# Late weight chunks split one slot later, turns one chunk later, row turns spread anew, two late orders changed

## The chip, the cores and the metric

One core of one Trainium2 chip. The metric is the device time of one execution in microseconds, the median of three runs.

## The reference

A graph of 1250 nodes with 1024 features (ten tiles of 128 rows) passes through one layer. `xn` is the normalised `x`.

```
x = x + gnn(xn) + mix(xn)
gnn: h = sigmoid(xn @ wenc.T + benc); agg = segment_sum((h @ conv)[src] * w, dst)
     hout = agg + h @ lin.T;          result hout @ wdec.T + bdec
mix: Q, K, V = ln(xn @ W + b); phi_Q = tanh(Q @ Wfq + bfq) + 1; phi_K = tanh(K @ Wfk + bfk) + 1
     scores of the mean Q against K -> softmax; KV = (phi_K * score).T @ V
     a = ln(phi_Q @ KV / (phi_Q @ Ksum)); result a + gelu(a @ W1 + b1) @ W2 + b2 + xn
x = x + ffn(ln(x)): router softmax, top 256 tokens for each of 8 experts,
     relu(tokens @ w1 + b1) @ w2 + b2, times the gate, added back by token
```

## The kernel before

It is written engine by engine, with an explicit order on each of the five engines and semaphores between them. Every float32 product is three passes of TensorE: each operand is split in a high part (a cast on ScalarE) and a low part (a subtraction on VectorE for weights, on GpSimd for `x`), and high*high, high*low and low*high are added up in PSUM.

**Stages in order.** The start turns the encoder weight (`wenc_high`/`wenc_low`) and normalises the ten tiles (`norm_x`). The main loop `main(n)` has 40 steps: the passes Q, K, FK and V (`PASSES`) of ten tiles each, NS = 40 and V0 = 30. A step multiplies one tile by the eight weight chunks of its pass, `k` = 0 to 7, 6 products of 512 columns for each chunk. Between chunks TensorE does smaller work: `turn(n-1)` transposes the normalised tile of the step before (passes Q and K), `visit(v)` adds the rows of a group of edges, and in steps 10 to 17 `turn_wdec` turns a piece of the decoder weight after chunk 6.

**The row chain of a step.** When a step's sum is done, VectorE adds the bias (`step_sum`), ScalarE squares, VectorE makes the reciprocal root and the tile `zn` (`step_norm`, L1177 to L1182), and TensorE turns it (L2228). After a visit TensorE's accumulator is copied, ScalarE makes the high parts of the next visit's five rows (`rows_high`), VectorE the low parts (`rows_low`, L1091), and GpSimd issues five indirect loads (L757) and then the low part of the next x tile (`split_low`, L746).

**Chunks.** Weights live in a ring of twelve slots. `slot_of_load(c)` says in which step SyncE loads chunk c into one of two staging buffers `wraw`, `slot_of_chunk(c)` in which step ScalarE casts it (`w_high`, L1741) and VectorE subtracts (`w_low`, L1006). A load waits for the split of the chunk two before it. Chunks 0 to 3 of the next pass are split in steps 1, 3, 5 and 7 of a pass, 4 to 7 all in its last step:

```
            return T * p + (2 * k + 1 if k < KD // 2 else T - 1)
```

**The pairs.** After the main loop come NQ = 5 pairs of tiles of the pass FQ (`fq_pair(i)`, L2471 to L2473), 24 products of 256 columns for each of eight sub-steps `n`. Pairs 0 and 4 go chunk by chunk (`by_k`), 1 to 3 output by output. The first 24 products of pair 0 need the sum of step 38 alone, the rest that of step 39. After sub-step 6 of pair 0 come the `left_visits`: edges that the groups left over, a loop that runs once here, a chain of GpSimd, VectorE, a small load of `left_d`, a gather of rows, one product (L2296), a copy and an add into `hout_d`. GpSimd starts it after the low parts of the second pair (`split_low`, L743), and SyncE loads `gain_v` and the first rows of `hout` after it (`left_done`). `turn_hout(t)` (L2287) turns tile t of `hout`: three in each of pairs 1, 2 and 3, at sub-steps 0, 3 and 6, and the last in pair 4.

**The tail.** Twelve chunks more, C0 = 40 to 51 (W1, W2, then four of `wdecT`), go through the same staging (`tail_high` L1947, `tail_low` L1327); those of the last pair reuse slots that TensorE frees chunk by chunk. `fin_step(t, u)` then does for each tile: the product with W1 (L2421), `attention(t+1)` (L2381), the turn of the GELU (L2430), the decoder product in two halves (L2442), the turn of the normalised result, and the product with W2 (L2457) with `turn_a(t+1)` (L2393) in it. Its counterpart on VectorE adds `b1` (L1434), makes the attention norm, subtracts, adds and normalises. At the end the router picks tokens, GpSimd gathers 128 rows twice for each expert, and `turn_tokens(e, h)` (L2577) turns them into the accumulator `tp`, which ScalarE and VectorE read as high and low part (L2060, L1617) before the next turn may use it.

Of the kernel before, what the change touches and what calls it, by code (L numbers as in the profile page):

```python
# [17 lines left out]
def build(nc, x, src, dst, edge_weight, wenc, benc, wdec, bdec, conv_w, lin_w,  # L18
# [42 lines left out]
    with ExitStack() as ctx:  # L61
# [203 lines left out]

        def list_acc(e):
            return tp[:, 512:520] if e == 1 else tp[:, 0:8]
# [73 lines left out]

        def kind_of(n):
            return PASSES[min(n // T, NP - 1)][0]
# [8 lines left out]
        def slot_of_chunk(c):  # L352
# [4 lines left out]
            return T * p + (2 * k + 1 if k < KD // 2 else T - 1)  # L357
# [89 lines left out]
        def _(sp):  # L447
# [11 lines left out]
            def load_chunk(c):  # L459
                p, k = divmod(c, KD)  # L460
                if c < 2:
                    sp.wait_ge(w_split, 4 + c + 1)
                else:
                    sp.wait_ge(w_split, UH + c - 1)
                to = wraw[:, c % 2, :]
# [118 lines left out]
            for i in range(NQ - 1):  # L584
                if i > 0:
                    load_hout(3 * i - 3)
# [5 lines left out]
                if i == 0:  # L592
                    sp.wait_ge(acc_read, NS)
                    sp.dma_start(beta_v, betav.partition_broadcast(P)).then_inc(gv_loaded, 16)
                    sp.wait_ge(left_done, 1)
                    sp.dma_start(gain_v, gv.partition_broadcast(P)).then_inc(gv_loaded, 16)
                else:
                    load_hout(3 * i - 2)
                if i == 1:
                    sp.wait_ge(kv_done, T)  # L600
                    load_row(bsum, b2)
                    load_row(xf, bdec)
                if i == 2:
# [4 lines left out]
                if i > 0:  # L608
                    load_hout(3 * i - 1)
# [12 lines left out]

            sp.wait_ge(x_lo, NS + T - 1)
# [10 lines left out]
            for c in (7, 8, 9):  # L634
# [3 lines left out]
            for c in (10, 11):  # L638
                load_chunk(KD * NP + c)
            sp.wait_ge(w_split, UH + NCH)  # L640
            load_x(0, 0)

            def fin_step(t, u):
# [9 lines left out]
                if not is_last(t, T):  # L653
                    if not (isinstance(t, int) and t == 0):
                        store_x2(t - 1)
                    load_x(t + 1, 1 - u)
# [228 lines left out]
        def _(dve):  # L885
# [232 lines left out]
            norm_x(1)  # L1118
            wenc_low(2)
            wenc_low(3)  # L1120
            x_low(1)
# [157 lines left out]
            for n in range(NS + 1):  # L1279
# [18 lines left out]
                if n == V0:  # L1298
                    softmax_part(2)
                for c in range(KD, KD * NP):  # L1300
                    if slot_of_chunk(c) == n:
                        w_low(c)
                if n > 0 and kind_of(q) in TURNS:
# [19 lines left out]
            def tail_low(c):  # L1323
# [3 lines left out]
                dve.tensor_tensor(slot_lo(s, r=r), wraw[0:r, c % 2, :], slot_hi(s, r=r).bitcast(F32), ALU.subtract).then_inc(  # L1327
# [44 lines left out]
            def attention_norm(t, between=None):  # L1372
# [24 lines left out]
                if isinstance(t, int) and t == 0:  # L1397
                    dve.wait_ge(row_loaded, 16 * NROW)
# [64 lines left out]
            def pair(i):  # L1463
# [9 lines left out]
                if i == NQ - 1:  # L1473
# [1183 lines left out]
```

## Time and profile before

| what | value |
|---|---|
| runs | 1418.71 us median of 3 (1417.29 to 1419.86) |
| the profiled execution | 1418.71 us, its span 1417.0 us |
| TensorE's mean granted clock | 0.958 of full speed |
| TensorE busy | 92% of the span |
| VectorE, ScalarE, GpSimd busy | 59%, 42%, 32% |

The span runs from the first to the last instruction of the core. Times in all views count from its start. In a timeline row the idle time before an instruction and what ended it stand in square brackets.

### The profile page before, as it was taken

How to read it: one execution, taken by the hardware profiler on the slowest of the kernel's cores; microseconds unless marked ns; L12 is line 12 of the kernel's file. 1: busy time of each engine (PE TensorE's matmuls, PEld its weight loads, DVE VectorE, ACT ScalarE, POOL GpSimd, SP SyncE). 2: the span in 40 equal slices, each digit the busy share in tenths (PEclk: the TensorE clock that was granted, in tenths of full speed). 3: DMA queues.
4: the chain of work that ended last, by engine and by line, in shares of the span. 5: the costliest groups of instructions: out<-in, count | busy, mean ns of one | idle time of the engine just before them, and what ended most of it. 6: DMA issues, size and time to landing. Idle time of an engine off the chain costs nothing. (4 is left out here: it accounts for less than half of the span.)

```text
span 1417.0 us, 19527 instructions
## 1 busy us (share of the span) xinstructions
PE 1305.9 (92%) x7151; PEld 1128.9 (80%) x7151; DVE 834.1 (59%) x1784; ACT 600.5 (42%) x909; POOL 449.2 (32%) x344
## 2 busy tenths in 40 slices
PE   4999989999999999999998799899999737999996
PEld 3788777778888888888887799788888626989985
DVE  4775488766665454465535223676777466676662
ACT  2433355556665554463432323433233222555562
POOL 1000265645654566575432112021121101121121
PEclk9999999999999999999999899999999955999998
DMA  7443467777886766777633664432322115789893
GB/s 196 178 149 129 152 209 199 196 205 234 230 238 197 212 186 190 192 242 178 193 114 127 210 205 140 140 119 82 132 84 98 54 62 192 211 258 257 237 273 58
DMA packets 85008, 246.45 MB, mean 174 GB/s; under 512 B 16716, under 2 KB 31403, under 8 KB 84925
## 3 DMA queue, kind: packets, MB, share of 16 engines
q1 hardware_dynamic: 46588, 138.31, 30.2%
q0 software_dynamic: 20912, 69.79, 21.0%
q10 hardware_dynamic: 17424, 37.25, 7.1%
q8 instruction: 51, 0.84, 0.2%
q14 instruction: 33, 0.26, 0.1%
HBM read 181.38 MB, written 63.93 MB: 173 GB/s over the span
## 5 line engine op out<-in xcount | busy, mean ns | idle before, releaser
L2342 PE MATMUL acc<-W,xh_all 128*128 128x512 f32 x640 | 255.0, 398 | 0.0
L2343 PE MATMUL acc<-W,xh_all 128*128 128x512 f32 x640 | 250.2, 391 | 0.0
L757 POOL DMA_INDIRECT W<-h_d,edge_cols x170 | 169.6, 998 | 175.2 <-PE mB L2242 132.0
L2345 PE MATMUL acc<-W,xl_all 128*128 128x512 f32 x640 | 197.9, 391 | 0.0
L1091 DVE SCALAR_TENSOR_TENSOR W<-W,edge_cols 128x500 fp32r<-128x500 f32 x170 | 114.2, 735 | 109.7 <-ACT W L1842 109.6
L746 POOL TENSOR_TENSOR xl_all<-raw,xh_all 128x1024 fp32r<-128x1024 f32 x40 | 96.1, 2402 | 215.7 <-ACT xh_all L1778 215.0
L1842 ACT ACTIVATE W<-W,edge_cols 128x500 fp32r<-128x500 f32 x170 | 106.5, 703 | 120.2 <-PE mB L2242 115.3
L2345 PEld LDWEIGHTS acc<-W,xl_all 128*128 128x128 f32 x640 | 120.4, 188 | 26.0
L2342 PEld LDWEIGHTS acc<-W,xh_all 128*128 128x128 f32 x640 | 120.5, 188 | 24.2 <-issue 0.5
L2343 PEld LDWEIGHTS acc<-W,xh_all 128*128 128x128 f32 x640 | 120.7, 189 | 23.8
L2587 PE MATMUL acc<-xh_all,W 128*128 128x256 f32 x256 | 74.8, 292 | 2.4 <-DVE xl_all L1617 2.4
L1006 DVE TENSOR_TENSOR W<-wraw,W 128x1024 fp32r<-128x1024 f32 x40 | 57.9, 1459 | 31.4 <-ACT W L1741 31.3
L2588 PE MATMUL acc<-xh_all,W 128*128 128x256 f32 x256 | 74.2, 290 | 0.0
L2589 PE MATMUL acc<-xl_all,W 128*128 128x256 f32 x256 | 74.1, 290 | 0.0
L1778 ACT CAST xh_all<-raw 128x1024 fp32r<-128x1024 f32 x40 | 42.1, 1053 | 58.1 <-PE acc L2345 52.9
L855 POOL DMA_INDIRECT raw<-xf_d,kv_sb x16 | 15.7, 984 | 156.0 <-PE tp L2577 83.5
L2471 PE MATMUL acc<-W 128*128 128x256 f32 x192 | 56.2, 293 | 5.9 <-DVE za L1165 5.9
L767 POOL DMA_INDIRECT hout_d<-kv_sb,row_i x34 | 58.9, 1732 | 5.7 <-issue 5.5
L866 POOL DMA_INDIRECT out_dram<-ot,kv_sb x16 | 26.6, 1662 | 99.9 <-DMA out_dram<-ot,kv_sb 69.7
L1741 ACT CAST W<-wraw 128x1024 fp32r<-128x1024 f32 x40 | 41.2, 1042 | 40.2 <-DMA wraw<-in_L_mix_Wfq_dram 9.9
L820 POOL CAST xh_all<-raw 125x512 fp32r<-125x512 f32 x10 | 6.1, 610 | 159.9 <-PE acc L2459 157.1
L2472 PE MATMUL acc<-W 128*128 128x256 f32 x192 | 55.1, 287 | 0.0
(425 smaller groups left out, 3317.1 us busy)
## 6 DMA issues: line engine op xcount, KB each, us to landing
wraw<-in_L_ffn_w_dram SPq DMA_DIRECT2D x32, 512.0 KB
raw<-xT_d SPq DMA_DIRECT2D x30, 512.0 KB, 5.0
za<-in_L_ffn_w_dram SPq DMA_DIRECT2D x16, 512.0 KB
zn<-in_L_ffn_w_dram SPq DMA_DIRECT2D x16, 512.0 KB
xT_d<-ot ACTq DMA_DIRECT2D x10, 512.0 KB, 2.6
qT_d<-ot ACTq DMA_DIRECT2D x10, 512.0 KB, 5.3
kT_d<-ot ACTq DMA_DIRECT2D x10, 512.0 KB, 4.2
raw<-kT_d SPq DMA_DIRECT2D x10, 512.0 KB, 4.7
```

The costliest lines, as they stand in the source:

```text
L746: nc.gpsimd.tensor_tensor(xl[n % 2], raw[:, n % 2, :], xh[n % 2].bitcast(F32), ALU.subtract).then_inc(x_lo, 1)
L757: nc.gpsimd.indirect_dma_start(rows_at(v, k).bitcast(F32), None, h2_d[:, :], bass.IndirectOffsetOnAxis(ap=src_t[:, c:c + 1].bitcast(U32), ...
L767: nc.gpsimd.indirect_dma_start(hout_d[:, :], bass.IndirectOffsetOnAxis(ap=row_i[:, v:v + 1].bitcast(U32), axis=0), agg_out[v % 2], None, c ...
L1006: dve.tensor_tensor(slot_lo(s), wraw[:, c % 2, :], slot_hi(s).bitcast(F32), ALU.subtract).then_inc(w_split, 1)
L1091: dve.scalar_tensor_tensor(rows_at(v, k), rows_at(v, k).bitcast(F32), w_t[:, c:c + 1], rows_hi_at(k).bitcast(F32), ALU.mult, ALU.subtract) ...
L1842: act.activation(rows_hi_at(k), rows_at(v, k).bitcast(F32), ACT.Copy, scale=w_t[:, c:c + 1]).then_inc(row_hi, 1)
L2342: pe.matmul(to, xh[u][:, xk], slot_hi(s, 512 * h, 512 * h + 512), start=k == 0, stop=False)
L2343: pe.matmul(to, xh[u][:, xk], slot_lo(s, 512 * h, 512 * h + 512), start=False, stop=False)
L2345: last = pe.matmul(to, xl[u][:, xk], slot_hi(s, 512 * h, 512 * h + 512), start=False, stop=k == KD - 1)
L2587: pe.matmul(to, slot_hi(s, w, w + P), xh_all[:, xk], start=k == 0, stop=False)
L2588: pe.matmul(to, slot_lo(s, w, w + P), xh_all[:, xk], start=False, stop=False)
L2589: last = pe.matmul(to, slot_hi(s, w, w + P), xl_all[:, xk], start=False, stop=k == KD - 1)
```

## The change

1. `slot_of_chunk`: chunks 6 and 7 of a pass are split in the first step of their own pass, no longer in the last step of the pass before. In step 30 VectorE's third part of the softmax comes after them.
2. In `main`, the turn comes after chunk 4 (was 3) and the visit after chunk 5 (was 4).
3. At the start VectorE does `wenc_low(2)` and `wenc_low(3)` ahead of `norm_x(1)`.
4. Pair 1 turns no tile of `hout` at sub-step 0; all turns move one place on, and pair 4 has two. On SyncE the x tiles of pair 2 and chunks 42 and 43 are loaded ahead of the wait for the left edges, no longer behind it.
5. Last pair: chunk 47 and its subtraction come earlier, chunks 49 and 50 after the tanh; chunk 50 is staged in `xf`, so that `x` of tile 0 can be loaded earlier.
6. Last tile: the GELU's turn comes between the two halves of the decoder product.
7. The second half of expert 0's tokens is turned into `acc[1]`, not `tp`.

```diff
@@ slot_of_chunk
-            return T * p + (2 * k + 1 if k < KD // 2 else T - 1)
+            return T * p + (2 * k + 1 if k < KD // 2 else T - 1 if k < KD - 2 else T)
@@ chunk staging
+        def staged(c):
+            return xf if c == NCH - 2 else wraw[:, c % 2, :]
...
+                elif c == NCH - 2:
+                    sp.wait_ge(bsum_ready, 1)
+                    sp.wait_ge(w_hi, UH + c - 1)
@@ SyncE, the pairs
-                if i > 0:
-                    load_hout(3 * i - 3)
+                if i > 1:
+                    load_hout(3 * i - 4)
...
+                if i == 1:
                     sp.wait_ge(left_done, 1)
                     sp.dma_start(gain_v, gv.partition_broadcast(P)).then_inc(gv_loaded, 16)
-                else:
-                    load_hout(3 * i - 2)
-                if i == 1:
+                    load_hout(0)
+                    load_hout(1)
@@ SyncE, the tail
-            for c in (7, 8, 9):
+            for c in (7, 8, 9, 10):
                 load_chunk(KD * NP + c)
             sp.wait_ge(side_stored, 16 * (KD + T))
             sp.dma_start(b1_row, b1.partition_broadcast(P)).then_inc(b1_loaded, 16)
-            for c in (10, 11):
-                load_chunk(KD * NP + c)
-            sp.wait_ge(w_split, UH + NCH)
+            sp.wait_ge(w_split, UH + NCH - 3)
             load_x(0, 0)
+            load_chunk(NCH - 1)
@@ VectorE, the start
-            norm_x(1)
             wenc_low(2)
             wenc_low(3)
+            norm_x(1)
@@ VectorE, the tail
+                    tail_low(KD * NP + 7)
...
-                    for c in (7, 8):
-                        tail_low(KD * NP + c)
+                    tail_low(KD * NP + 8)
                     a_low(0)
-                    for c in (9, 10):
-                        tail_low(KD * NP + c)
...
-                    tail_low(KD * NP + 11)
+                    for c in (9, 10, 11):
+                        tail_low(KD * NP + c)
@@ TensorE, main
-                    if k == 3 and n > 0 and kind_of(n - 1) in TURNS:
+                    if k == 4 and n > 0 and kind_of(n - 1) in TURNS:
                         turn(n - 1)
-                    if v is not None and k == 4:
+                    if v is not None and k == 5:
                         visit(v)
@@ TensorE, fin_step
+                if not is_last(t, T):
+                    turn_gelu()
...
                 for h in range(2):
+                    if h == 1 and is_last(t, T):
+                        turn_gelu()
@@ TensorE, between(i, n)
-                    if n in (0, 3, 6):
-                        turn_hout(3 * (i - 1) + n // 3)
+                    if n in (0, 3, 6) and (i, n) != (1, 0):
+                        turn_hout(3 * (i - 1) + n // 3 - 1)
...
+                    if n == 1:
+                        turn_hout(T - 2)
@@ TensorE, turn_tokens
-                if e > 0 or h > 0:
+                if e > 0:
                     pe.wait_ge(tok_lo, 2 * e + h)
+                elif h > 0:
+                    pe.wait_ge(x2_ready, T)
```

How the orders move, at three places. VectorE at the border of the passes Q and K (step 9, then step 10; L1006 or L1019 subtracts a chunk, L1208 or L1221 copies the turned tile out), before:

```order
L1006 TENSOR_TENSOR W<-wraw,W 128x1024 [waits w_hi] x4
L1208 TENSOR_SCALAR ot<-tp,cols 128x128 [waits stored0,turned]
L1208 TENSOR_SCALAR ot<-tp,cols 128x128 x3
L1216 TENSOR_REDUCE qacc<-ot 128x4 [waits evac_d]
L1165 SCALAR_TENSOR_TENSOR za,lns<-acc,bias 128x1024 [waits acc_ready,tanh_done,dve_chain]
...
L1182 TENSOR_SCALAR zn<-za,lns 128x1024 [waits dve_chain]
L1083 TENSOR_TENSOR hw_all<-iota_f,edge_cols 128x640 [waits edge_used]
L1208 TENSOR_SCALAR ot<-tp,cols 128x128 [waits stored1,turned]
L1208 TENSOR_SCALAR ot<-tp,cols 128x128 x3
```

and with the change:

```order
L1019 TENSOR_TENSOR W<-wraw,W 128x1024 [waits w_hi] x2
L1221 TENSOR_SCALAR ot<-tp,cols 128x128 [waits stored0,turned]
L1221 TENSOR_SCALAR ot<-tp,cols 128x128 x3
L1229 TENSOR_REDUCE qacc<-ot 128x4 [waits evac_d]
L1178 SCALAR_TENSOR_TENSOR za,lns<-acc,bias 128x1024 [waits acc_ready,tanh_done,dve_chain]
...
L1195 TENSOR_SCALAR zn<-za,lns 128x1024 [waits dve_chain]
L1096 TENSOR_TENSOR hw_all<-iota_f,edge_cols 128x640 [waits edge_used]
L1019 TENSOR_TENSOR W<-wraw,W 128x1024 [waits w_hi] x2
L1221 TENSOR_SCALAR ot<-tp,cols 128x128 [waits stored1,turned]
```

Two of the four subtractions of step 9 now stand in step 10, behind the tile `zn` and the comparison of a visit, ahead of the copy out.

SyncE in pairs 0 and 1 (`raw<-qT_d` are x tiles of the pairs, `za<-in_L_mix_gv_dram` is gain_v, `W<-hout_d` rows to turn), before:

```order
L522 DMA raw<-qT_d 128x1024 [waits stored1,x_lo]
L594 DMA bias<-in_L_mix_betav_dram 128x1024 [waits acc_read]
L596 DMA za<-in_L_mix_gv_dram 128x1024 [waits left_done]
L547 DMA W<-hout_d 128x500 [waits hout_added,left_done]
L522 DMA raw<-qT_d 128x1024 [waits stored0,x_lo]
L469 DMA wraw<-in_L_mix_W_dram 128x2x512 [waits w_split] x2
L522 DMA raw<-qT_d 128x1024 [waits stored1,x_lo]
L547 DMA W<-hout_d 128x500
L550 DMA zn<-in_L_mix_b_dram 128x1024 [waits kv_done]
```

and with the change:

```order
L531 DMA raw<-qT_d 128x1024 [waits stored1,x_lo]
L603 DMA bias<-in_L_mix_betav_dram 128x1024 [waits acc_read]
L531 DMA raw<-qT_d 128x1024 [waits stored0,x_lo]
L478 DMA wraw<-in_L_mix_W_dram 128x2x512 [waits w_split] x2
L531 DMA raw<-qT_d 128x1024 [waits stored1,x_lo]
L606 DMA za<-in_L_mix_gv_dram 128x1024 [waits left_done]
L556 DMA W<-hout_d 128x500 [waits hout_added,left_done]
L556 DMA W<-hout_d 128x500
L559 DMA zn<-in_L_mix_b_dram 128x1024 [waits kv_done]
```

Three entries, four loads of 512 KB, now stand ahead of the wait for `left_done`, and two loads of `hout` behind it.

ScalarE in the last pair (125 rows: a chunk of wdecT; `xh_all<-tp` is the high part of `a`), before:

```order
L1947 CAST W<-wraw 125x1024 [waits w_used,wraw_loaded0]
L1955 CAST xh_all<-tp 128x1024 [waits fq_sum,s2_ready]
L1947 CAST W<-wraw 125x1024 [waits w_used,wraw_loaded1]
L1947 CAST W<-wraw 125x1024 [waits w_used,wraw_loaded0]
L1883 ACTIVATE ot<-acc,bfq_col 128x2x128 [waits stored1,kv_done,stored0,fq_sum]
L1883 ACTIVATE ot<-acc,bfq_col 128x2x128 [waits fq_sum] x7
L1947 CAST W<-wraw 125x1024 [waits fq_sum,wraw_loaded1]
L1889 DMA phiqT_d<-ot 128x1024 [waits fq_plus]
```

and with the change:

```order
L1959 CAST W<-wraw 125x1024 [waits w_used,wraw_loaded0]
L1967 CAST xh_all<-tp 128x1024 [waits fq_sum,s2_ready]
L1895 ACTIVATE ot<-acc,bfq_col 128x2x128 [waits stored1,kv_done,stored0,fq_sum]
L1895 ACTIVATE ot<-acc,bfq_col 128x2x128 [waits fq_sum] x7
L1959 CAST W<-wraw 125x1024 [waits w_used,wraw_loaded1]
L1959 CAST W<-zn 125x1024 [waits w_used,wraw_loaded0]
L1959 CAST W<-wraw 125x1024 [waits fq_sum,wraw_loaded1]
L1901 DMA phiqT_d<-ot 128x1024 [waits fq_plus]
```

The eight tanh stand ahead of chunks 49 and 50, of which the second is read from `zn`.

## Rows read from the trace of the kernel before

**Rows 1.** The page's busy times: us, share of the span, instructions
```profile
PE 1305.9 (92%) x7151; PEld 1128.9 (80%) x7151; DVE 834.1 (59%) x1784; ACT 600.5 (42%) x909; POOL 449.2 (32%) x344
```

**Rows 2.** What TensorE waited for, whole run: us in total, times, longest
```profile
PE tp L2228 <- DVE zn L1182: 10.7, 13, 2.7
PE acc L2149 <- DVE W L963: 8.3, 1, 8.3
...
PE tp L2393 <- DVE za L1404: 3.6, 2, 3.4
...
PE acc L2381 <- ACT ot L1883: 2.8, 1, 2.8
...
PE mB L2430 <- ACT raw L1980: 2.6, 2, 1.7
PE tp L2577 <- issue: 2.4, 1, 2.4
```

**Rows 3.** Timeline of ScalarE, then VectorE, start: start us, us, idle before
```profile
19.49 2.02 ACT L1685 CAST W<-acc 128x500 fp32r<-128x500 f32 x4 [0.42 <-ACT ot L1710]
...
20.24 1.27 DVE L906 BATCH_NORM_STATS2 bn<-raw 128x6 f32<-128x512 f32 x2
...
24.73 2.42 DVE L963 TENSOR_TENSOR W<-acc,W 128x500 fp32r<-128x500 f32 x4
```

**Rows 4.** Timeline of GpSimd, VectorE, TensorE and SyncE, end of pass Q
```profile
295.91 2.42 POOL L746 TENSOR_TENSOR xl_all<-raw,xh_all 128x1024 fp32r<-128x1024 f32 x1
...
297.11 1.26 DVE L1179 SCALAR_TENSOR_TENSOR lns<-lns 128x1 f32<-128x1 f32 x1
...
307.83 1.23 DVE L1006 TENSOR_TENSOR W<-wraw,W 128x1024 fp32r<-128x1024 f32 x1 [1.00 <-ACT W L1741]
...
311.09 1.22 DVE L1165 SCALAR_TENSOR_TENSOR za<-acc,bias 128x1024 f32<-128x1024 f32 x1
...
299.47 1.09 PE L2228 MATMUL tp<-ident,zn 128*128 128x128 f32 x8 [0.35 <-DVE zn L1182]
...
315.73 1.09 PE L2228 MATMUL tp<-ident,zn 128*128 128x128 f32 x8 [1.95 <-DVE zn L1182]
...
320.77 0.60 PE L2279 MATMUL mA<-ident,za 128*125 128x128 f32 x4
...
309.52 0.37 SPq L566 DMA_DIRECT2D za<-in_L_gnn_wdec_dram  x1
```

**Rows 5.** DMA issues of the same stretch: count, size, us to landing
```profile
za<-in_L_gnn_wdec_dram SPq DMA_DIRECT2D x2, 250.0 KB, 5.7
```

**Rows 6.** Timeline of TensorE, then GpSimd, first two FQ pairs
```profile
757.45 0.55 PE L2471 MATMUL acc<-W 128*128 128x256 f32 x1 [5.92 <-DVE za L1165]
...
761.38 0.28 PE L2471 MATMUL acc<-W 128*128 128x256 f32 x1
...
778.84 1.08 PE L2296 MATMUL mB<-za 128*128 128x500 f32 x2 [0.40 <-DMA za<-h_d,za]
...
793.57 1.22 PE L2287 MATMUL mB<-ident,W 128*125 128x128 f32 x4 [7.92 <-DMA W<-hout_d]
...
805.10 0.60 PE L2287 MATMUL mB<-ident,W 128*125 128x128 f32 x4
...
762.00 6.21 POOL L743 TENSOR_TENSOR xl_all<-raw,xh_all 128x1024 fp32r<-128x1024 f32 x2 [16.11 <-ACT xh_all L1874]
```

**Rows 7.** Timeline of four engines, last FQ pair and first tile
```profile
888.92 0.30 SPq L475 DMA_DIRECT2D wraw<-wdecT_d  x1
...
892.89 1.05 ACT L1947 CAST W<-wraw 125x1024 fp32r<-125x1024 f32 x1 [1.72 <-DMA wraw<-wdecT_d]
...
903.19 0.68 DVE L1434 TENSOR_TENSOR raw<-mB,edge_cols 128x512 f32<-128x512 f32 x1
...
909.85 1.71 DVE L929 TENSOR_TENSOR nw<-nw 128x1 f32<-128x1 f32 x1
...
909.15 2.39 POOL L825 TENSOR_TENSOR wraw<-wraw,zn 128x1024 f32<-128x1024 f32 x1 [39.89 <-ACT wraw L1963]
```

More of the change, by code:

```diff
@@ L264, in build, with token_acc @@
         wbuf = [wraw[:, 0, :], wraw[:, 1, :], za[:, 0, :], zn[:, 0, :]]
+        def token_acc(e, h):
+            return acc[1] if (e, h) == (0, 1) else tp
         def list_acc(e):
@@ L602, in _ @@
                     load_row(xf, bdec)
+                if i > 1:
+                    load_hout(3 * i - 3)
                 if i == 2:
@@ L607, in _ @@
                         load_chunk(KD * NP + c)
-                if i > 0:
-                    load_hout(3 * i - 1)
+                if i > 1:
+                    load_hout(3 * i - 2)
             def load_pq(t):
@@ L621, in load_x @@
                     sp.dma_start(rest[:, u, :], x[ds(t * P, P), :]).then_inc(x_loaded[u], 16)
+            load_hout(T - 2)
             sp.wait_ge(x_lo, NS + T - 1)
@@ L655, in fin_step @@
                         store_x2(t - 1)
+                    else:
+                        sp.wait_ge(w_split, UH + NCH)
                     load_x(t + 1, 1 - u)
@@ L1302, in _ @@
                         w_low(c)
+                if n == V0:
+                    softmax_part(2)
                 if n > 0 and kind_of(q) in TURNS:
@@ L1946, in tail_high @@
                 r = P if c < NCH - KE else RE
-                act.copy(slot_hi(ring(c), r=r), wraw[0:r, c % 2, :]).then_inc(w_hi, 1)
+                act.copy(slot_hi(ring(c), r=r), staged(c)[0:r]).then_inc(w_hi, 1)
             C0 = KD * NP
@@ L2019, in _ @@
             tail_high(C0 + 5)
+            hout_out(T - 2)
             tail_high(C0 + 6)
+            tail_high(C0 + 7)
             act.wait_ge(x_scaled, 1)
             apply_a(0)
-            tail_high(C0 + 7)
             hout_out(T - 1)
@@ L2026, in _ @@
             a_high(0)
-            tail_high(C0 + 9)
-            tail_high(C0 + 10)
             for n in range(KD):
                 pair_tanh(NQ - 1, n)
-            tail_high(C0 + 11)
+            for c in (9, 10, 11):
+                tail_high(C0 + c)
             pair_store(NQ - 1)
@@ L2059, in tokens_high @@
                     act.wait_ge(up_done, FMLP * e)
-                act.copy(tok_hi_by[:, :, h, :], tp[:, :].rearrange("p (j c) -> p j c", c=P)).then_inc(tok_hi, 1)
+                act.copy(tok_hi_by[:, :, h, :], token_acc(e, h)[:, :].rearrange("p (j c) -> p j c", c=P)).then_inc(tok_hi, 1)
             def relu_high(e, m):
@@ L2426, in fin_step, with turn_gelu @@
                     attention(t + 1)
-                pe.wait_ge(gelu_ready, t + 1)
-                for j in range(FMLP):
-                    last = pe.transpose(mB[:, j * P:(j + 1) * P], z1[:, j * P:(j + 1) * P], ident[:, :])
-                last.then_inc(s4_ready, 1)
+                def turn_gelu():
+                    pe.wait_ge(gelu_ready, t + 1)
+                    for j in range(FMLP):
+                        last = pe.transpose(mB[:, j * P:(j + 1) * P], z1[:, j * P:(j + 1) * P], ident[:, :])
+                    last.then_inc(s4_ready, 1)
+                if not is_last(t, T):
+                    turn_gelu()
                 if isinstance(t, int) and t == 0:
@@ L2493, in between @@
                 elif i < NQ - 1:
-                    if n in (0, 3, 6):
-                        turn_hout(3 * (i - 1) + n // 3)
+                    if n in (0, 3, 6) and (i, n) != (1, 0):
+                        turn_hout(3 * (i - 1) + n // 3 - 1)
                 else:
@@ L2576, in turn_tokens @@
                 for j in range(KD):
-                    last = pe.transpose(tp[:, j * P:(j + 1) * P], by_feature[:, j, :], ident[:, :])
+                    last = pe.transpose(token_acc(e, h)[:, j * P:(j + 1) * P], by_feature[:, j, :], ident[:, :])
                 last.then_inc(tok_turned, 1)
```

10 lines of the change are left out of this document (4 added, 6 removed).

## Prediction

> **What bounds the kernel now.** I read the page first: TensorE is busy 92% of the span [rows 1], and no other engine comes near, so only an idle stretch of TensorE, or one at its lower clock, can be won or lost. Then the list of what TensorE waited for, of which the change touches eight lines [rows 2, 6]; the reader is to see that they are of two kinds. Thirteen small waits for the tile `zn` make 10.7 us; the others are single ones, at the start (8.3), twice at the border of main loop and pairs (5.9 and 7.9, rows 6), in the last pair and the first tile (2.8 and 3.4), in the last tile (1.7) and ahead of the experts (2.4). Last I read the timelines around each, for what ends a wait once the present cause is gone. A wait saves its length only if nothing else ends a moment later, and that is the question at every edit here. The profiled execution took 1418.71 us, 1.7 us over its span of 1417.0, and equals the median of the runs, so the sum below comes off 1418.7 as it stands. About 0.2% (2.8 us) is what a measurement of this kernel can tell from no change.
>
> **Start: -4.1.** ScalarE has all four casts done at 21.5 [rows 3]. VectorE comes free at about 20.4 but does `norm_x(1)` first, 20.24 to 24.7, then the four subtractions, 2.42 us, that TensorE waits for until 27.3. With the order changed these run from 20.5 to 23.1, so TensorE starts 4.1 us sooner. `norm_x(1)` is next late: it takes 4.5 us, to 27.6, and TensorE, which does the first half of tile 0 meanwhile, needs it 4.4 us after its start (31.7 - 27.3), at 27.6. It just fits. Bounds: 3 to 4.2.
>
> **Turns and late chunks in Q and K: -0.2.** Of the thirteen waits one would expect most to go, as a chunk more of other work (1.4 us: a step from turn to turn has 14.3 us of work, a good 11 of it eight chunks) lies ahead of each turn. I don't expect it. In steps 3 to 9 the waits are one closed chain: the visit frees GpSimd for five indirect loads, behind these stands its subtraction (295.91 to 298.33), VectorE's operation on one column sits beside it and ends only as it ends (297.11 + 1.26 = 298.37), `zn` is ready 1 us later and the turn follows [rows 4]. Visit and turn are both moved by one chunk, so the distance from one visit to the next turn stays, and with it each wait (0.3 to 0.8). At the edges of the chain something is won: 1.4 in steps 1 and 2 (the chunk fills part of the longest wait), then 1.95 in step 10 [rows 4], where VectorE no longer has two subtractions ahead of the sum, and 0.7 and 0.2 at two turns behind.
>
> But step 10 gets a **new wait**. SyncE has the load of the decoder piece behind the loads of chunks 16 and 17, and these wait for the splits of chunks 14 and 15, which are now made in step 10. From turn to turn TensorE had 14.31 us of work (315.73 - 1.95 - 299.47), of which five chunks come after the end of step 9, so step 9 ends at about 307.0; VectorE then needs 4.7 for sum and norm (311.09 to the turn at 315.73), some 0.8 for the comparison and 2.4 for two subtractions (1.23 each [rows 4]), to 315.0. The load goes out at 315.4 (it went at 309.5) and takes 5.7 to land [rows 5]: 321.1. TensorE would reach `turn_wdec` at 313.8 plus the 5.0 that lie between turn and `turn_wdec` now, less one chunk, 317.4. It waits 3.6 us and goes on at 321.1, where it was at 320.8 before. So the gain up to there is gone (+0.3), and behind it 0.7 and 0.2 remain, less some products at the lower clock after the wait. I take 0.2. Bounds: 2.2 slower (VectorE's subtractions are held for as long as GpSimd's operation takes, 2.4) to 9 faster (all but the first two small waits go).
>
> The 1.26 us in rows 4 are those of an operation on 128 numbers beside GpSimd's on a whole tile; the two end together. The Trainium skill (GPSIMD Engine Reference, section 1, Specifications) says that GpSimd shares its SBUF interfaces with VectorE, and that those with two SBUF inputs contend. A subtraction of a chunk has two. By that rule late subtractions that fall beside GpSimd's 2.4 us are held, and this term would be +2.2, not -0.2.
>
> **Border of main loop and pairs: -7.7.** This is the largest term. VectorE has four subtractions ahead of the sum of step 39, the last waiting for its load; TensorE stands 5.92 us, and then runs 18 products in 3.93 us [rows 6] where 18 at full clock take 2.2 (a sub-step of 24 takes 2.87). With two of them moved behind the sum, both costs go, 7.7 us: TensorE goes on at 751.5. It then needs 20.99 - 1.8 = 19.2 us (778.84 - 0.40 - 757.45, less the slow start) to the left edges: 770.7. But their rows come at 778.84, and this chain doesn't start from TensorE: it starts as GpSimd ends two subtractions at 768.2, whose tiles and casts hang on the load of chunk 41, that on the split of chunk 39, and that on its own load. I find no link that gets shorter by more than 1 us. So TensorE waits **8 us at the left edges** in place of 5.9 before, and pays the slow start there. What is won is the third: `turn_hout(0)` stood 7.92 us after sub-step 0 of pair 1. Now it comes after sub-step 3, the rows having landed by 793.6 at the latest. From the left edges on: 778.84 + 1.1 + five sub-steps (14.3) + 1.8 = 796.0, and sub-step 3 ended at 805.10 before [rows 6]. That is 9.1; one turn (0.4) has only gone to a later place, and 1 us I give for the four loads of 512 KB that now go out just ahead of the left edges' two small transfers. Bounds: 4.5 (these lose 3 more, and the slow start is longer) to 15 (the left chain moves with TensorE).
>
> **Last pair and first tile: -2.4.** The tanh no longer stand behind the load of chunk 50, so `attention(1)` starts without its 2.8 us. Next late is the GELU: on VectorE `b1` (903.19) stands behind chunk 51, whose load waits for the split of chunk 49. That moves behind tanh and `plus_ones`, to 896.6; a load of this kind took 4.0 us (888.92 to 892.89 [rows 7]), cast and subtraction 2.3, so `b1` comes at 903.0. TensorE waits some 4.6 us there and starts slow. VectorE, however, need not wait for `attention(1)` (1.1 us) and loses less beside GpSimd, whose addition (909.15 to 911.54) held an operation on one column for 1.71 [rows 7], since `x` is loaded sooner. `turn_a(1)` is then about 1.5 us sooner, and warm, 0.9 more. Bounds: 0 to 5.
>
> **Last tile -1.7, tokens -2.4.** The first half of the decoder product (2.7 us) covers the wait for the GELU (its longest, 1.7 us) [rows 2], and the second half and a turn cover what its copy and subtraction then take. The second turn of tokens follows the first (2.4, rows 2), if its gather has landed; it was issued 1.5 us behind the first. Bounds: 3 to 4.2 together.
>
> **Sum.** 4.1 + 0.2 + 7.7 + 2.4 + 1.7 + 2.4 = 18.5, so 1418.7 - 18.5 = **1400.2 us**.
>
> **Rivals.** *A, every wait that the edits aim at goes* and none takes its place: 8.3 is cut by 4.1, then 10.7, 5.9, 1.8, 7.9, 2.8, 3.4, 1.7, 2.4, in all 40.7: 1378. For it: each has a cause that the change removes. Against: the left chain above. Halfway, with the left chain moving along or the turns gone, 1390. *B, the loads now issued early hold up the left edges' transfers and the first rows of `hout`*: 3 to 4 us more in the border term and the last pair's at zero: 1405 to 1408. The Trainium skill (DMA: Bandwidth & Descriptors, Issuing engines are not separate DMA queues) says that transfers of all engines share the same 16 DMA engines and interleave; by it B's delay is the time of up to 2 MB more in flight. *D, the late subtractions stand beside GpSimd's* and are held 2.4 us, the decoder piece with them: 1402.6. In step 10 it has no indirect loads ahead of it and should be over. *C, slower*: the visit, a chunk later, ends 2 chunks before its step and the five rows behind it end after the step's sum is there. If the turn then comes later by the chunk once more, because some engine's own order (ScalarE's cast of the next x tile stands behind these rows) is now the tight one, each of the 17 turns in steps 2 to 19 pays 1.4 us: +23.8, so 1424. It decides from where the rows end more than 1.4 us after the sum. That the chain from visit to turn has seven chunks of TensorE's work beside it before and after speaks against it. That the change doesn't do what it says I exclude: the orders show it.
>
> **How the numbers follow.** Forecast 0.50, D 0.08, A or halfway 0.14, B 0.2, C 0.05, nothing measurable 0.03. The range leaves out A's far end and C: **1391 to 1410**. Faster by over 0.2% are forecast, D, A and B, 0.92, less a little for costs left unseen: 0.9; same 0.04; slower 0.06.
>
> **What would show it.** TensorE's first encoder product at 23.2. A wait of 3 to 4 us at L2291, where there was none, and still seven small waits for `zn` in pass Q. No wait at the first `turn_hout`, but one of 7 to 10 us for the gather of the left edges. A wait of some 4 us for the GELU of tile 0 and none of 2.8 at `attention(1)`. Wrong would be: waits for `zn` gone in steps 3 to 9, or grown to 1 to 2 us each (C); left edges without a wait (A).

## The result, and the profile after

| | median | profiled execution | its span |
|---|---|---|---|
| before | 1418.58 us (1417.29 to 1419.86, 4 runs) | 1418.71 us | 1417.0 us |
| changed | 1404.20 us (1403.14 to 1405.98, 4 runs) | 1405.98 us | 1404.3 us |

The ratio is 0.990, with an interval of 0.9885 to 0.9914: faster by 14.4 us where 18.5 were forecast. The profiled execution is the slowest of its four, so what its trace adds up to is 12.7 (1417.0 - 1404.3).

What TensorE waited for in the changed kernel, to be read beside [rows 2]:

```profile
PE mB L2308 <- DMA za<-h_d,za: 11.2, 1, 11.2
...
PE tp L2240 <- DVE zn L1195: 6.7, 9, 2.3
PE mA L2291 <- DMA za<-in_L_gnn_wdec_dram: 5.9, 1, 5.9
...
PE mB L2443 <- ACT raw L1992: 4.1, 2, 3.9
PE acc L2161 <- DVE W L976: 3.9, 1, 3.9
...
PE tp L2405 <- DVE za L1418: 0.7, 2, 0.4
```

Five single waits of [rows 2, 6] are gone (5.9 for `za`, 7.9 for `hout`, 2.8 at `attention`, 1.7 in the last tile, 2.4 ahead of the experts), three shrank, and three are new or grown: 11.2 at the left edges, 5.9 for the decoder piece, 3.9 for the first GELU. For a balance I took the start of the same TensorE instruction in both traces and subtracted; this is the lead over the kernel before. "Term measured" is what the lead grows by from the row above:

| at | lead, us | term measured | forecast |
|---|---|---|---|
| step 0 of the main loop (161.09 before) | 4.0 | start 4.0 | 4.1 |
| step 21 (468.93) | 0.2 | passes Q and K -3.8 | 0.2 |
| sub-step 2 of pair 1 (799.34) | 6.5 | border 6.3 | 7.7 |
| `fin_step(2)` (946.16) | 9.4 | last pair 3.0 | 2.4 |
| last product with W2 (1123.78) | 11.4 | last tile 1.9 | 1.7 |
| first expert product (1192.77) | 14.1 | tokens 2.6 | 2.4 |
| last expert product (1403.60) | 12.3 | experts -1.8 | 0 |

Of the six forecast terms four hold within 0.6, the border is 1.4 short, and Q and K have the wrong sign. The last row was in no term of the forecast. Of its 1.8 us, 1.5 need not be the change's doing. Of the five middle stretches from the first product of one expert to that of the next, one or two take 28.2 us in place of 26.7 in every trace of this case: one in the kernel before, two in the changed one, but also two in "slots alone" and "spread alone" below, whose code there is that of the kernel before. What makes such a stretch longer stays open.

The small waits for `zn` in steps 3 to 9 are as they were; two of the seven:

```profile
236.58 1.09 PE L2240 MATMUL tp<-ident,zn 128*128 128x128 f32 x8 [0.81 <-DVE zn L1195]
...
295.48 1.09 PE L2240 MATMUL tp<-ident,zn 128*128 128x128 f32 x8 [0.35 <-DVE zn L1195]
```

In the kernel before the same two are 0.80 and 0.35 [rows 4]. SyncE and TensorE in step 10 of the changed kernel, a timeline:

```profile
309.61 1.46 SPq L476 DMA_DIRECT2D wraw<-in_L_mix_Wfk_dram  x2
311.17 0.37 SPq L575 DMA_DIRECT2D za<-in_L_gnn_wdec_dram  x1
...
319.32 1.22 PE L2291 MATMUL mA<-ident,za 128*125 128x128 f32 x4 [5.92 <-DMA za<-in_L_gnn_wdec_dram]
```

and the windows view of the stretch behind it (columns: us, busy time and count of each engine, granted clock, DMA share, GB/s):

```profile
319.00:327.00 8.00, 7.68 (x25) 6.26 (x26) 1.99 (x7) 3.91 (x6) 2.40 (x1) 0.65 0.65 253
```

The piece is ordered 1.6 us after the first of two loads of 512 KB and takes 8.1 us to arrive (319.32 - 311.17). In the kernel before it stood at 309.52 [rows 4], behind the same two loads, the first 2.7 us ahead, and took 5.1 by the DMA view of 307 to 320:

```profile
306.86 2.56 SPq L467 DMA_DIRECT2D wraw<-in_L_mix_Wfk_dram  x2
```

So the two loads ahead of it alone don't make it slow. What is new beside it are the gathers of GpSimd, first in the changed kernel, then in the kernel before, where they start 6.9 us after the piece was ordered and it has landed:

```profile
308.64 1.82 POOL L770 DMA_INDIRECT W<-h_d,edge_cols  x1 [0.30 <-issue]
...
316.41 1.01 POOL L757 DMA_INDIRECT W<-h_d,edge_cols  x1 [0.30 <-issue]
```

and an x tile and a bias of 512 KB each, ordered within 1.1 us behind it. No run tells these apart. After the wait come products at a mean clock of 0.65. TensorE's lead falls from 5.4 to -0.3 within this step. GpSimd, VectorE and TensorE at the border:

```profile
763.46 4.86 POOL L756 TENSOR_TENSOR xl_all<-raw,xh_all 128x1024 fp32r<-128x1024 f32 x2 [17.84 <-ACT xh_all L1886]
768.26 0.63 POOL L790 DMA_DIRECT2D za<-left_d  x1
777.59 1.05 POOL L793 DMA_INDIRECT za<-h_d,za  x1 [8.70 <-DVE za L1122]
...
775.49 0.15 DVE L1115 COPY za<-edge_cols 128x1 f32 x1 [9.44 <-issue]
...
781.51 2.00 PE L2308 MATMUL mB<-za 128*128 128x500 f32 x2 [11.21 <-DMA za<-h_d,za]
798.65 0.60 PE L2299 MATMUL mB<-ident,W 128*125 128x128 f32 x4
```

The same three in the kernel before, from the load of `left_d` to the gather:

```profile
768.16 0.63 POOL L777 DMA_DIRECT2D za<-left_d  x1
774.56 1.05 POOL L780 DMA_INDIRECT za<-h_d,za  x1 [5.77 <-DVE za L1109]
...
772.46 0.15 DVE L1102 COPY za<-edge_cols 128x1 f32 x1 [4.14 <-issue]
```

GpSimd issues the load of `left_d` at 768.26, where it had done so at 768.16 before, although TensorE is now 8.1 us ahead. The row that VectorE waits for (2 KB) takes 7.2 us, in place of 4.3. The first turn of `hout` has no wait.

### The profile page after: what moved, and what is told of

Read it like the earlier page. It is cut to its first block and busy times, and to the rows that moved or that the text cites. A ratio compares the mean times of both kernels' runs of the same rounds, so it can differ in the third digit from the quotient of the medians.

```text
span 1404.3 us, 19528 instructions
## 1 busy us (share of the span) xinstructions
PE 1305.5 (93%) x7151; PEld 1129.6 (80%) x7151; DVE 835.6 (60%) x1784; ACT 597.5 (43%) x909; POOL 445.7 (32%) x344
## 5 line engine op out<-in xcount | busy, mean ns | idle before, releaser
L1019 DVE TENSOR_TENSOR W<-wraw,W 128x1024 fp32r<-128x1024 f32 x40 | 55.0, 1392 | 8.5 <-ACT W L1753 8.5
L1178 DVE SCALAR_TENSOR_TENSOR za<-acc,bias 128x1024 f32<-128x1024 f32 x30 | 36.5, 1218 | 33.3 <-PE acc L2357 33.3
```

## The experiments

Twelve kernels, each timed in rounds beside the kernel before. "Difference" is the median less that of the kernel before in the same session. The kernel before had medians of 1416.4 to 1419.4 in the sessions, so two kernels are better compared by their differences than by their medians; by the intervals each difference is known to 2 to 4 us. The five right columns are the lead over the kernel before by the traces, as above, at step 9, step 12, sub-step 3 of pair 0, pair 2, and the last tile. A trace is one execution: "last pair undone" has the changed kernel's code up to pair 3, and its leads at step 12 and pair 2 are 1.8 and 2.3 us larger than the changed kernel's. A difference of that size between two leads can be chance.

| kernel | median | difference | ratio, interval | step 9 | step 12 | pair 0 | pair 2 | tile 9 |
|---|---|---|---|---|---|---|---|---|
| changed | 1404.2 | -14.4 | 0.9885 to 0.9914 | 5.4 | -0.3 | 8.1 | 6.5 | 9.5 |
| slots undone | 1396.4 | -20.0 | 0.9838 to 0.9868 | 5.3 | 4.4 | 5.3 | 12.2 | 14.2 |
| decoder piece first | 1397.0 | -19.4 | 0.9846 to 0.9876 | 6.3 | 8.5 | 16.9 | 15.5 | 19.5 |
| turns undone | 1408.5 | -7.9 | 0.9923 to 0.9950 | 4.7 | -3.0 | 5.3 | 4.2 | 7.2 |
| left edges early | 1397.0 | -19.4 | 0.9841 to 0.9875 | 6.9 | -0.1 | 8.4 | 12.8 | 15.9 |
| slots alone | 1427.5 | +8.1 | 1.0037 to 1.0075 | 0.1 | -6.8 | 1.5 | -7.4 | -7.8 |
| spread alone | 1412.0 | -7.4 | 0.9931 to 0.9969 | -0.7 | -0.6 | 0.2 | 7.3 | 7.4 |
| loads wait | 1401.8 | -17.5 | 0.9848 to 0.9902 | 5.9 | -0.2 | 8.2 | 10.2 | 12.2 |
| visit first | 1404.8 | -14.5 | 0.9878 to 0.9926 | 4.6 | -0.2 | 9.6 | 7.2 | 10.9 |
| all three | 1388.2 | -31.2 | 0.9766 to 0.9800 | 6.6 | 8.8 | 17.2 | 23.9 | 25.7 |
| all three, slots undone | 1396.1 | -23.3 | 0.9822 to 0.9854 | 5.9 | 5.9 | 5.2 | 16.8 | 19.5 |
| start alone | 1413.8 | -5.6 | 0.9949 to 0.9976 | 4.4 | 5.0 | 5.6 | 6.9 | 7.9 |
| last pair undone | 1408.8 | -10.6 | 0.9909 to 0.9947 | 5.7 | 1.5 | 9.9 | 8.8 | 9.1 |

**Slots undone** (part 1 taken out of the changed kernel).

```diff
-            return T * p + (2 * k + 1 if k < KD // 2 else T - 1 if k < KD - 2 else T)
+            return T * p + (2 * k + 1 if k < KD // 2 else T - 1)
...
```

The rest of the edit puts the third part of the softmax in step 30 ahead of the subtractions again.

> The changed kernel with chunks 6 and 7 of a pass split in its last step but one slot again (part 1 alone undone). My theory: at the border the 7.9 us that part 1 took from VectorE's chain only lengthened the wait for the left edges, whose chain starts at GpSimd and not at TensorE; so the wait for za before the pairs is back (about 5.9, and 1.8 of slow clock) and the wait for the left edges falls from 11.2 to about 3.5, with no net cost. In step 10 the decoder piece is loaded before chunks 16 and 17 are held up, so the wait of 5.9 at turn_wdec is gone. Net 8 us faster than the changed kernel, about 1396. Rival: part 1 is worth its 7.9 us at the border; then the time is 1404 to 1406 (5.9 gained in step 10, 7.9 lost at the border).

Its waits:

```profile
PE acc L2488 <- DVE za L1178: 5.5, 1, 5.5
...
PE mB L2308 <- DMA za<-h_d,za: 3.0, 1, 3.0
```

The wait for `za` is back with 5.5, the one at the left edges falls from 11.2 to 3.0, and the one for the decoder piece is gone. Measured 1396.4: without part 1 the changed kernel is 5 to 8 us faster (4.7 by the leads at the last tile, 5.6 by the differences, 7.8 by the medians). The rival (1404 to 1406) is out.

**Slots alone** (part 1 in the kernel before).

> The kernel before with part 1 of the change alone (chunks 6 and 7 of a pass split a slot later). My theory: no gain at all. At the border the waits for za (5.9 us and 1.8 of slow clock) go and come back whole at the left edges, since GpSimd starts their chain at the same time as before; in step 10 the wait of 1.95 at the turn is exchanged for one of 4 to 7 us at turn_wdec, with slow products behind it. Slower than the kernel before by 3 to 5 us, about 1420.5 where before is 1416.5. Rival: the 7.7 us that I gave part 1 at the border in the prediction are its own: then 3 to 4 us faster than before, about 1413.

```profile
PE mB L2296 <- DMA za<-h_d,za: 8.4, 1, 8.4
PE mB L2287 <- DMA W<-hout_d: 8.0, 1, 8.0
...
PE mA L2279 <- DMA za<-in_L_gnn_wdec_dram: 7.4, 1, 7.4
```

No gain at the border, as expected: the lead goes from -6.8 to +1.5 and back to -7.4. The loss in step 10 was under-estimated: 6.9 us (0.1 to -6.8), of which 7.4 is the wait, less 1.95 that went at the turn, and the rest slow products. So 8.1 slower, not 3 to 5; sign and place as expected.

**Decoder piece first** (on SyncE the first load of `wdec` stands ahead of chunks 16 and 17).

```diff
             for n in range(NS):
                 load_raw(n + 2)
+                if n == T:
+                    sp.wait_ge(edge_step, LEFT_READY)
+                    sp.wait_ge(h_turned, T)
+                    sp.dma_start(wd_in, wdec[0:P, :]).then_inc(side_loaded[0], 16)
...
```

At the old place, behind the chunk loads, the load of piece 0 is taken out.

> The changed kernel with the load of the first decoder piece ahead of chunks 16 and 17 on SyncE. My theory: the wait of 5.9 us at turn_wdec in step 10 goes, with the products at low clock behind it, and nothing takes its place; TensorE stays 5.6 us ahead up to the end, since the border's chain starts from TensorE's steps 38 and 39: about 1398.5. Rival: what is gained before the border is paid back there or at another transfer that does not move with TensorE: 1403 to 1404.

Issued at 298.04, 13 us sooner, it costs no wait at all; SyncE's row and TensorE's:

```profile
298.04 0.37 SPq L566 DMA_DIRECT2D za<-in_L_gnn_wdec_dram  x1
...
312.29 0.60 PE L2291 MATMUL mA<-ident,za 128*125 128x128 f32 x4
```

1397.0, 5.0 below the changed kernel by the differences, 7.2 by the medians. In step 10 the lead grows by 2.2, since the turn's wait of 1.95 is gone too; in the changed kernel it falls by 5.6. The lead over the changed kernel is 8.8 at step 12, 8.8 in pair 0 and 9.0 at pair 2, so nothing is paid back. The rival (1403 to 1404) is out. What cost the 5.6 was the piece's place on the queue, behind two loads that wait for the late splits; with the splits early ("slots undone") the wait is gone too.

**Turns undone** (turn after chunk 3, visit after chunk 4, in the changed kernel).

```diff
-                    if k == 4 and n > 0 and kind_of(n - 1) in TURNS:
+                    if k == 3 and n > 0 and kind_of(n - 1) in TURNS:
...
-                    if v is not None and k == 5:
+                    if v is not None and k == 4:
```

> The changed kernel with turn and visit a chunk earlier again (part 2 alone undone). My theory: the distance from visit to turn is what sets the small waits for zn, so those of steps 3 to 9 stay as they are (0.3 to 0.8 each); only the first two (1.4 us) and two later ones (0.5) come back: 1.5 to 2 us slower than the changed kernel, about 1406. Rival: the chunk later is what cut the total for zn from 10.7 to 6.7: 4 us slower, 1408, with the waits of steps 3 to 9 grown by 1.4 each at worst (1414).

From step 2 to step 10 the lead stays at 4.7 throughout, as it stays at 5.35 from step 3 to 10 in the changed kernel: both have the same small waits there. So up to there the chunk later is worth only the 1.35 us of steps 1 and 2. In step 10 the decoder piece was ordered at 311.86 and waited for until 322.15:

```profile
311.86 0.37 SPq L575 DMA_DIRECT2D za<-in_L_gnn_wdec_dram  x1
...
322.15 1.22 PE L2291 MATMUL mA<-ident,za 128*125 128x128 f32 x4 [8.09 <-DMA za<-in_L_gnn_wdec_dram]
```

10.3 us for the same 250 KB. That need not be the order's doing: in three kernels with the changed kernel's code up to this place the piece took 9.4 (loads wait), 9.3 (left edges early) and 7.8 (last pair undone). By the leads this kernel is 2.3 behind the changed one at the last tile, where 1.5 to 2 were expected; by the medians it is 4.3 and by the differences 6.5. As a time that is nearer to the rival (4) than to my forecast; its mechanism is out, since no small wait has grown. What makes the rest is not shown.

**Visit first** (visit after chunk 4, turn after chunk 5).

```diff
-                    if k == 4 and n > 0 and kind_of(n - 1) in TURNS:
+                    if k == 5 and n > 0 and kind_of(n - 1) in TURNS:
...
-                    if v is not None and k == 5:
+                    if v is not None and k == 4:
```

> The changed kernel with the visit after chunk 4 and the turn after chunk 5, so that the distance from a visit to the next turn is a chunk (1.4 us) longer. My theory of the closed chain: the waits for zn in steps 3 to 9 (0.3 to 0.8 each) all go and the one of 2.3 in step 2 falls below 1, 5 us in all up to step 10; the wait at turn_wdec stays about 6 us, and nothing behind it takes the gain back: 5 us faster than the changed kernel, about 1399. Rival: the visit, one chunk earlier, now waits for its rows, or the later turn delays the next tile: within 1 us of the changed kernel, 1404.

A miss in time: 1404.8, the rival's. The wait of 2.3 in step 2 is gone, and the lead at step 3 is 9.5 in place of 5.4. But in steps 3 to 6 TensorE stands four times, for 7.0 us in all, and at step 7 the lead is down to 3.5. From step 7 on there is no wait for `zn` left, as I had expected for all of them, and the lead grows by 0.5 a step. All waits for `zn` together are 7.0 us, where the changed kernel has 6.7:

```profile
207.45 1.09 PE L2240 MATMUL tp<-ident,zn 128*128 128x128 f32 x8 [1.88 <-DVE zn L1195]
...
224.21 1.09 PE L2240 MATMUL tp<-ident,zn 128*128 128x128 f32 x8 [0.85 <-DVE zn L1195]
...
240.38 1.09 PE L2240 MATMUL tp<-ident,zn 128*128 128x128 f32 x8 [1.86 <-DVE zn L1195]
257.14 1.09 PE L2240 MATMUL tp<-ident,zn 128*128 128x128 f32 x8 [2.38 <-DVE zn L1195]
271.28 1.03 PE L2240 MATMUL tp<-ident,zn 128*128 128x128 f32 x8
```

For the first of them, VectorE and GpSimd ahead of the wait at 207.45:

```profile
197.42 5.48 DVE L1104 SCALAR_TENSOR_TENSOR W<-W,edge_cols 128x500 fp32r<-128x500 f32 x5
202.82 1.21 DVE L1178 SCALAR_TENSOR_TENSOR za<-acc,bias 128x1024 f32<-128x1024 f32 x1
...
198.90 2.82 POOL L759 TENSOR_TENSOR xl_all<-raw,xh_all 128x1024 fp32r<-128x1024 f32 x1 [2.33 <-ACT xh_all L1790]
```

GpSimd's subtraction, no longer behind the five gathers, now falls beside the five operations of `rows_low`, which take 5.48 us in place of 3.34, and the sum of the step comes 2.1 later than in the changed kernel (202.82, there 200.72). That is one part; the other is that VectorE starts them no sooner than there (197.42, there 197.46), although TensorE is 4.2 us further. The grouped view of `rows_low` (min/median/max in ns), first in the changed kernel:

```profile
L1104 DVE SCALAR_TENSOR_TENSOR W<-W,edge_cols x170: 723/731/772, 182.3 to 706.8; 128x500 fp32r<-128x500 f32 x170
```

then with the visit first:

```profile
L1104 DVE SCALAR_TENSOR_TENSOR W<-W,edge_cols x170: 724/733/2876, 182.2 to 704.0; 128x500 fp32r<-128x500 f32 x170
```

One operation took 2.88 us, where GpSimd's subtraction beside it took 2.82. The five take 5.48 us ahead of each of the four waits, and 3.3 again from 262.16 on, where the waits end:

```profile
247.11 5.48 DVE L1104 SCALAR_TENSOR_TENSOR W<-W,edge_cols 128x500 fp32r<-128x500 f32 x5
262.16 3.33 DVE L1104 SCALAR_TENSOR_TENSOR W<-W,edge_cols 128x500 fp32r<-128x500 f32 x5
```

So moving TensorE's work made GpSimd's operation meet another operation of VectorE for four steps, and from step 7 on it costs TensorE nothing. Such a hold agrees with what the Trainium skill (GPSIMD Engine Reference, section 1, Specifications) says of the SBUF interfaces that the two engines share.

**Spread alone** (part 4 in the kernel before).

> The kernel before with part 4 alone (turns of hout spread anew, x tiles and chunks 42 and 43 loaded ahead of the wait for the left edges). My theory: the 7.9 us at the first turn of hout and about 2 us of slow products behind it go; the load of left_d takes 7 us in place of 4.2 beside the loads now in flight, which costs 3 at the left edges and up to 1.3 of slow clock. Faster by 6 to 7 us, about 1410. Rival: part of what the border gives is owed to part 1, so part 4 alone gives 2 to 3: 1414.

As expected in size and place: 7.4 us faster where 6 to 7 were expected, and the lead grows from 0.2 to 7.3 between pair 0 and pair 2, with only 2.8 us of wait at the left edges. Together with "slots alone" this settles who earns the border's gain: counted from step 21, part 4 earns 7.9 (-0.6 to 7.3), part 1 by itself loses 1.1 (-6.3 to -7.4), and the two make 6.3 in the changed kernel (0.2 to 6.5).

**Loads wait** (the four loads of part 4 go out after the gather).

```diff
+                if i == 1:
+                    sp.wait_ge(left_got, 16)
                 load_raw(NS + 2 * i + 2)
```

> The changed kernel with one wait more on SyncE: the x tiles of pair 2 and chunks 42 and 43 are loaded only when the gather of the left edges has landed. My theory: the load of left_d (2 KB) takes 4 to 4.5 us again in place of 7.1, as no 512 KB loads are in flight beside it; the wait at the left edges falls from 11.2 to about 8.2 and the time by 3 us, about 1401. Rival: the 7.1 us have another cause (the GpSimd queue, the loads of chunks 40 and 41): no change, 1404.

GpSimd's rows and TensorE's:

```profile
767.84 0.63 POOL L792 DMA_DIRECT2D za<-left_d  x1
774.25 1.05 POOL L795 DMA_INDIRECT za<-h_d,za  x1 [5.78 <-DVE za L1124]
...
778.17 2.01 PE L2310 MATMUL mB<-za 128*128 128x500 f32 x2 [7.93 <-DMA za<-h_d,za]
```

From the load to the gather 6.4 us, as in the kernel before (768.16 to 774.56), where the changed kernel has 9.3. So 2.9 us are the price of 2 MB in flight beside a transfer of 2 KB, and TensorE's wait falls by 3.3. By the differences the kernel is 3.1 faster than the changed one, as expected. Rival B of the prediction was this mechanism. It agrees with the Trainium skill (DMA: Bandwidth & Descriptors, Issuing engines are not separate DMA queues): the small load goes out from GpSimd and the large ones from SyncE, and still they share.

**Left edges early** (`left_d` is loaded ahead of GpSimd's two subtractions, and the next row of it behind each gather). The part of the edit that moves the first load:

```diff
+                if i == 0:
+                    pool.wait_ge(left_stored, 16)
+                    pool.wait_ge(side_stored, 16 * KD)
+                    pool.wait_ge(hout_added, 16 * NG)
+                    pool.wait_ge(sv_ready, T)
+                    pool.dma_start(lv, left_d[0:1, :].rearrange("a c -> (a c)").partition_broadcast(P)).then_inc(
+                        left_loaded, 16)
                 for h in range(2):
                     split_low(NS + 2 * i + 2 + h)
...
```

> The changed kernel with GpSimd's first load of left_d ahead of the low parts of the second pair, no longer behind them (the next row of left_d is fetched behind each gather). My theory: the 7.1 us of this 2 KB transfer are then hidden behind the two subtractions, and the gather goes out at about 768.4: the wait of 11.2 us at the left edges falls to 2 or 3 and the slow products behind it shrink; 8 to 9 us faster, about 1395.5. Rival: the next link is the first rows of hout or the x tiles of pair 1, and most of it is paid there: 1400 to 1402.

```profile
754.32 0.63 POOL L824 DMA_DIRECT2D za<-left_d  x1 [8.93 <-DVE ot L1211]
...
769.15 1.03 POOL L788 DMA_INDIRECT za<-h_d,za  x1 [0.93 <-DVE za L1127]
...
775.43 2.01 PE L2313 MATMUL mB<-za 128*128 128x500 f32 x2 [5.36 <-DMA za<-h_d,za]
```

The gather goes out 8.4 sooner (777.59 to 769.15), but now it is the one beside the large loads: 6.3 us to TensorE's product in place of 3.9. So 6.1 are won there (from pair 0 to pair 2 the lead gains 4.4, where it loses 1.6 in the changed kernel), not 8 or 9; 5.0 by the differences.

**All three** edits in the changed kernel.

> The changed kernel with three edits together: the first decoder piece loaded ahead of chunks 16 and 17; left_d loaded ahead of GpSimd's low parts of the second pair; the x tiles of pair 2 and chunks 42 and 43 loaded only when the gather of the left edges has landed. From the runs of each alone: 7 to 8 for the first, 6.4 for the second, and the gather, which took 6.3 us with the loads beside it, back to 4: another 2. In all 15 to 17 faster than the changed kernel: 1387 to 1389. Rival: the gains don't add, since the left edges' chain and TensorE then meet: 1393.

```profile
PE mB L2315 <- DMA za<-h_d,za: 3.1, 1, 3.1
```

1388.2, 31.2 below the kernel before, a ratio of 0.978, and within the 1387 to 1389 expected. The three edits give 5.0, 5.0 and 3.1 one at a time, by the differences, and all together 16.8 (31.2 - 14.4): the gains add, the rival (1393) is out, and the gather takes 3.96 us again (760.35 to 764.31). **The same with part 1 undone:**

> The kernel with the three edits, and part 1 of the change undone in it. My theory: with the decoder piece and the left edges out of the way, the late split of chunks 6 and 7 now pays: without it the turn wait of step 10 (2 to 3 us with its slow products) and the border's 5.9 and 1.8 come back, of which the left edges give back some 3. So about 7 us slower than the kernel with the three edits, 1395. Rival: part 1 is worth nothing at either place (the waits for zn and at the border are covered by something else): the same time as with it.

1396.1. So the late split, which costs 8.1 us by itself and 5 to 8 in the changed kernel, is worth 7.9 (6.2 by the leads at the last tile) in the kernel with the three edits, where the decoder piece costs no wait and the left edges 3.1 in place of 11.2.

**Start alone** (part 3 in the kernel before).

> The kernel before with part 3 alone (norm_x(1) behind the four encoder subtractions). My theory: TensorE starts 4 us sooner and, as step 10 of this kernel has no wait at turn_wdec and the border's chains all start from TensorE, keeps it up to the end: 3.5 to 4.5 faster than the kernel before. Rival: the row chain of steps 1 to 3 or another fixed transfer gives some of it back: 2 or less.

The lead is 4.6 at step 0 and 5.0 at step 12 and at no point between them below 4.4: with no wait for the decoder piece the gain of the start is kept. The rival (2 or less) is out. The median gives 5.6, more than the 3.5 to 4.5 expected, the ends of the interval 3.4 and 7.2. That the lead is 7.9 at the last tile comes from an execution that is the fastest of its eight.

**Last pair undone** (part 5 taken out of the changed kernel: chunk 50 in `wraw` again, chunks 9 and 10 ahead of the tanh, `x` loaded behind all).

> The changed kernel with part 5 undone (order of the last pair). My theory: the wait of 2.8 us at attention(1) and that of 3.4 at turn_a(1) come back, the GELU's wait of 3.9 falls below 1: 3 us slower than the changed kernel from the second tile on, as the two traces differed there. Rival: the early loads of pair 4's chunks had a part in it: 1 us or less.

```profile
PE tp L2403 <- DVE za L1413: 3.3, 2, 3.0
...
PE acc L2391 <- ACT ot L1892: 2.5, 1, 2.5
...
PE mB L2441 <- ACT raw L1989: 2.0, 2, 1.4
```

From pair 2 to the last tile the lead grows by 0.3, against 3.0 in the changed kernel: part 5 is worth 2.7, by the differences 3.8. The waits of 3.4 and 2.8 in [rows 2] are back, as 3.0 and 2.5; the GELU's is 1.4, not below 1.

## Why the prediction was right, and where it was not

**Start, last tile, tokens:** first encoder product at 22.7, waits of 1.7 and 2.4 gone, 4.0, 1.9 and 2.6 against 4.1, 1.7 and 2.4. The start's own mechanism is shown by "start alone"; the last two only by the traces.

**Turns: right in kind.** The seven waits of steps 3 to 9 stayed (0.3 to 0.8), as a chain closed in itself would have it, and 1.35 came at steps 1 and 2 against 1.4. "Turns undone" shows it in its trace; its median leaves some us unexplained. "Visit first" shows that the account was incomplete: a chunk more between visit and turn took the waits away in steps 7 to 9, but not in 3 to 6, where GpSimd's subtraction and VectorE's own order stretch the chain at another place.

**The new wait in step 10: right in place and cause, wrong in size; this is the step that failed.** Forecast 3.6 us and no net loss (+0.3), measured 5.9 and a loss of 5.6. The resume of TensorE came 3.6 later than forecast and the clock took the rest. The end of step 9 was put at 307.0 of the old timeline, and step 10's first product stands there at 308.17, so the splits and the load came 1.1 later. The transfer was taken at the 5.7 of [rows 5], a median of two pieces of the kernel before, and took 8.1: 2.4. The row was no measure for it: in the kernel before, the next x tile, the bias and the five gathers were ordered only as that first piece landed (314.4, 314.8 and from 316.4); with them beside it the same code gave 7.8 to 9.4. And the products at the lower clock, 1.7, were not priced here, though they were at the border. The sum also dropped the 1.4 won in steps 1 and 2, which should have stood beside the +0.3. With it the term would have been some 1.6. Measured 3.8 slower, the term lies outside its own bound of 2.2 slower; the total held because the range had room for it and no other term missed by more than 1.4. "Decoder piece first" confirms the cause.

**Border: right in its main claim.** The left edges' chain did not move with what TensorE gained ahead of it (768.26 against 768.16), and took back what part 1 gave; that the gain is the turn of `hout` alone, the term had said, and "slots alone" and "spread alone" show it: all of it is part 4's. But 1 us for the four early loads was too little: 2.9, by "loads wait". So TensorE waited 11.2 at the left edges, not 8 (7 to 10 among the signs), and the term is 6.3 against 7.7.

**Last pair: right,** with the wait for the GELU where it was expected (3.9 against 4.6). 2.4 forecast, 3.0 in the traces, 2.7 by the undone part.

**Rivals.** A is out in the changed kernel, and its "halfway" is what "all three" reaches: 1388. B's mechanism is real, 2.9 us at the left edges, of which the forecast had 1; but the turns of `hout` did not wait for their rows, and the last pair's gain did not fall to zero. D did not happen in step 10: both late subtractions take 2.35 us together. C did not happen. The experts, at 0 in the forecast, cost 1.8 us in this one execution; other kernels' traces with the same code there gain 0.9 (slots undone, all three). Together: 18.5 - 4.0 (Q and K) - 1.4 (border) - 1.8 (experts) + 0.9 (the other four terms) = 12.2, and 0.4 more come behind the last expert product.

## What to carry to other kernels

Work taken off an engine ahead of a wait is worth nothing if another chain, started by a different engine, ends later: follow that chain to its own start, and shorten it first. Here the same edit cost 5 to 8 us in the changed kernel and gained 8 (6 by the traces) once the decoder piece and the left edges' transfers were ordered differently.

A small transfer that somebody waits for must be ordered ahead of large prefetches, on its queue and in time; take its duration from a row with as many bytes in flight beside it, not merely behind the same loads.

When a step is delayed in the hope of hiding a wait, find what the wait is made of. If it turns in a loop (turn, visit, gathers, subtraction, turn), delaying all of it changes nothing, and lengthening one link can bring another into play.

## What the runs showed that was not expected

A transfer of 250 KB took 5.1 to 10.3 us, and in four kernels with the same code up to it 7.8 to 9.4. One of 2 KB took 4.3, and 7.2 with 2 MB in flight beside it. The gather of the left edges took 3.9 alone and 6.3 beside four loads of 512 KB. A wait of 5.9 us for TensorE was followed by a stretch of 8 us at a mean granted clock of 0.65, which cost 1.7 more (the lead falls from 1.45 at the end of the wait to -0.3 at the next step). And `rows_low`, never above 0.77 us an operation in the changed kernel, was held to 2.88 by a GpSimd subtraction that came 4 us sooner.
